# A patch embedding, attention and mixed feed-forward kernel on eight cores: the order of TensorE's work while the patches load, the variance column, and the store of the result

## The chip, the cores and the metric

The kernel runs on the 8 cores of one Trainium2 chip, each with 8 of the 64 images. No core waits for another. The metric is the device time of the slowest core, in microseconds. A core has five engines with their own instruction streams: TensorE (PE, the matmuls), VectorE (DVE), ScalarE (ACT), GpSimd (POOL) and SyncE (SP, which here only issues transfers). They meet by semaphores.

## The reference

```python
# x: 64 images, 4 x 96 x 96 -> 9 patches of 32 x 32 x 4 = 4096 values each
y = _layernorm(patches, ln1_g, ln1_b)
y = jnp.einsum('bnd,dk->bnk', y, W_proj) + b_proj      # 4096 -> 192
h = _layernorm(y, ln2_g, ln2_b)
...
h = h + attention(_layernorm(h))                       # 12 heads, 9 tokens, out1 - exp(lambda_p) * out2
h = h + ffn(_layernorm(h))                             # 192 -> 768 -> 192, tanh gelu, weights masked by alphas
```

The layer norm over the 4096 values of a patch needs each patch's mean and variance. Its result has 192 values for each of 576 tokens; a core computes 72 of them.

## The kernel before

A core has T = 72 tokens (8 images of 9). The 4096 values of a patch are NK = 32 slices of 128, one slice for each matmul of the projection; `project(k0, k1)` runs slices k0 to k1 - 1 and adds them up in the bank `Y`. Everything is f32, and an f32 matmul is two instructions in the profile.

The patches come in XC = 4 chunks of 8 slices (`x_in[c]`), the weights in 11 pieces (`PIECES`, `w_in[w]`: five of four slices, then six of two). SyncE issues them in turn: chunk 0, piece 0, chunk 1, piece 1, and so on to chunk 3 and piece 3, then the other pieces, then the weights of the later layers. ScalarE's queue issues the small inputs, among them `aff` (the scale and shift of the second layer norm, one row).

The mean and variance are not applied ahead of the projection. For each chunk VectorE multiplies by the gain (L469, `xg`), ScalarE squares the patches (L366, `xsq`), and VectorE adds halves (L472) and halves again (L473, `xsum`). TensorE's `patch_sums(c)` (L629) multiplies these sums by a matrix of 1/4096, which gives mean and mean square in the bank `STAT`. After chunk 3, VectorE forms the variance (L487 to L489), ScalarE its root (L374, L376), and VectorE corrects the last slices, those from LATE = 28 on (L491 to L500, `late_ok`), and forms two rows `mustd` (mean and deviation, L496, `mustd_ok`). With them `crows` (L503) and a matmul of two rows (L656) put the correction for the earlier slices into `Y` ahead of the last two slices.

The second layer norm needs eps times the variance of each token as a column (token on the partition). Before, TensorE turns the deviation row into a column (L650, into a spare column of `STAT`), VectorE copies it (L505) and squares it times EPS (L507). ScalarE adds it in the logarithm of L345.

`keep_warm(n)` is n matmuls of zeros (bf16, 128 x 512, L603) whose result nobody reads. TensorE's stream is an order written out by hand: a zeros block of `WARM_START`, the broadcast of `aff` to all tokens (L610, `aff_ps`), three more zeros, then projection, sums, the factors of the feed-forward mixing (L639, `CO_PS`) and the image masks of the attention (L643). What a stream has queued runs in this order and waits in this order. ScalarE's stream around `aff` is:

```python
            act.activation(xsq[:, 0], xr[:, 0], ACT.Square).then_inc(xsq_ok, 1)
            act.wait_ge(aff_ps, 1)
            act.activation(g2[:, :], AFF_PS[:, 0:HID], ACT.Copy).then_inc(g2_ok, 1)
            for c in range(1, XC):
                act.wait_ge(x_in[c], 16)
                act.activation(xsq[:, c], xr[:, c], ACT.Square).then_inc(xsq_ok, 1)
```

The result `res` (L593) lies in four strips of 32 partitions, of which 18 hold tokens. Four transfers store it, two issued by SyncE (L262), two by ScalarE (L439).

Of the kernel before, what the change touches and what calls it, by code (L numbers as in the profile page):

```python
# [25 lines left out]
ALU = mybir.AluOpType  # L26
# [3 lines left out]
CORES = 8  # L30
P = 128
BATCH, CH, IMG, PATCH = 64, 4, 96, 32
SIDE = IMG // PATCH
NTOK = SIDE * SIDE
BC = BATCH // CORES
T = BC * NTOK
# [27 lines left out]

WARM_START, WARM_LN2 = 9, 8

# [9 lines left out]
def build_program():  # L76
    nc = bass.Bass("TRN2", target_bir_lowering=False)

    def dram(name, shape, kind="ExternalInput"):
        return nc.dram_tensor(name, shape, F32, kind=kind).ap()  # L80
# [13 lines left out]
    w1_d = dram("w_out", [P, MT, HID])  # L94
    out_d = dram("out", [T, HID], kind="ExternalOutput")

# [5 lines left out]
    def sem(name):  # L102
        return ctx.enter_context(nc.semaphore(name))

    with ctx:
# [102 lines left out]
        var1_ok, std1_ok, mustd_ok = sem("var1_ok"), sem("std1_ok"), sem("mustd_ok")  # L208
        stdcol_ok, stdcol_used = sem("stdcol_ok"), sem("stdcol_used")
        early_ok, late_ok, crows_ok, z_ok = sem("early_ok"), sem("late_ok"), sem("crows_ok"), sem("z_ok")  # L210
# [26 lines left out]
        def _(sp):  # L237
# [22 lines left out]
            sp.wait_ge(res_ok, 1)  # L260
            for u in range(0, TG, 2):
                sp.dma_start(out_d[u * TU:(u + 1) * TU], res[u * STRIP:u * STRIP + TU, :]).then_inc(out_done, 16)  # L262
            sp.wait_ge(out_done, 16 * TG)

# [76 lines left out]
        def _(act):  # L341
# [91 lines left out]
            for m in range(MT):  # L433
                act.wait_ge(pre_ok, m + 1)
                act.activation(gT[:, m, :], pre[:, m, :], ACT.Gelu_apprx_tanh,  # L435
                               bias=b0[:, m:m + 1]).then_inc(gelu_ok, 1)
            act.wait_ge(res_ok, 1)
            for u in range(1, TG, 2):
                act.dma_start(out_d[u * TU:(u + 1) * TU], res[u * STRIP:u * STRIP + TU, :]).then_inc(out_done, 16)  # L439

        @block.vector
        def _(dve):
            n = [0]

            def step(ins):

                n[0] += 1
                ins.then_inc(dve_step, 1)
                dve.wait_ge(dve_step, n[0])
# [53 lines left out]
            dve.tensor_tensor(crows[r, :], Y[r, 0:HID], crow[r, :], ALU.add).then_inc(crows_ok, 1)  # L503
            dve.wait_ge(stdcol_ok, 1)
            dve.tensor_copy(sm[0:T, 30:31], STAT[0:T, 2 * T:2 * T + 1]).then_inc(stdcol_used, 1)  # L505
            dve.wait_ge(stdcol_used, 1)
            step(dve.tensor_scalar(sm[0:T, 31:32], sm[0:T, 30:31], sm[0:T, 30:31], EPS, ALU.mult, ALU.mult))  # L507

# [88 lines left out]
        def _(pe):  # L597
# [10 lines left out]
            pe.wait_ge(const_ok, CONSTS)  # L608
            pe.wait_ge(aff_in, 16)
            pe.matmul(AFF_PS, ones[0:1, 0:T], aff[:, :], start=True, stop=True).then_inc(aff_ps, 1)  # L610
            keep_warm(3)
            pe.wait_ge(gb_ok, 1)
# [20 lines left out]
            project(0, 4)  # L633
            patch_sums(0)
            keep_warm(1)
            project(4, 8)
            patch_sums(1)
            pe.wait_ge(mixr_ok, 1)
            pe.matmul(CO_PS, mix[:, 2 + NCO:2 + NCO + P], mixr[:, :], start=True, stop=True).then_inc(co_ps, 1)  # L639
            patch_sums(2)  # L640
            pe.wait_ge(far_ok, 1)
            for t in range(2):
                pe.matmul(S_PS[t], own_img, other_img, start=True, stop=False, skip_group_check=True)  # L643
            project(8, 12)
            keep_warm(1)
            project(12, 16)
            patch_sums(3).then_inc(stat_ok, 1)
            project(16, LATE).then_inc(early_ok, 1)
            pe.wait_ge(mustd_ok, 1)
            pe.matmul(STAT[0:T, 2 * T:2 * T + 1], mustd[RG:ROWS, :], ident[RG:ROWS, RG + 1:RG + 2], start=True,  # L650
                      stop=True).then_inc(stdcol_ok, 1)
            pe.wait_ge(late_ok, 1)
# [7 lines left out]
            pe.wait_ge(bo_ok, 1)  # L660
            pe.wait_ge(stdcol_used, 1)
            pe.matmul(H1_PS, ones[0:1, :], bo_c[:, :], start=True, stop=False, skip_group_check=True)
# [230 lines left out]
```

## Time and profile before

| | |
|---|---|
| median of 3 runs | 55.04 us (54.35, 55.04, 56.01) |
| profiled execution | 54.43 us |
| its spans, cores 0 to 7 | 49.4, 49.3, 49.2, 49.4, 48.8, 51.2, 49.1, 49.7 us |
| busy on core 5: PE, DVE, ACT, POOL | 43.3, 24.5, 17.0, 15.6 us |
| bytes moved by a core | 6.60 MB, 6.49 MB of it read |

A span runs from a core's first instruction to its last. The time of a run is longer than the longest span: here 54.43 against 51.2 us. Times in the rows are microseconds from the start of the core's span, unless marked ns. Matmuls are pipelined, so the durations of a group of matmuls in the timeline overlap the next group by some 0.1 to 0.2 us.

### The profile page before, as it was taken

The numbers are of one execution on the slowest core, as the hardware profiler recorded it, in microseconds if no ns is written. First come the engines' busy times: TensorE is split into PE (matmuls) and PEld (weight loads), VectorE is DVE, ScalarE is ACT, GpSimd is POOL, SyncE is SP. The second block draws the span as 40 slices with busy tenths as digits, with TensorE's granted clock in tenths as the row PEclk, the third lists the DMA queues.
The fourth block names the chain that finished last, engine by engine and source line by source line (L and its number), as shares of the span: only waits on it lengthen the run. The fifth ranks groups of instructions, "written<-read, shape, count | busy, mean of one in ns | idle before, by whom it ended". The sixth has DMA issues, their size and how long they took to land.

```text
span 51.2 us, 1069 instructions; the slowest of 8 cores (48.8 to 51.2 us)
## 1 busy us (share of the span) xinstructions
PE 43.3 (85%) x296; PEld 32.4 (63%) x296; DVE 24.5 (48%) x66; ACT 17.0 (33%) x50; POOL 15.6 (30%) x34
## 2 busy tenths in 40 slices
PE   0599979495199999999999999999999999999700
PEld 0233349194169789996554789977977346999400
DVE  0930773938696002688326517617784232472210
ACT  0810703105082000310006343384548038896000
POOL 3300744900000000070000164979899920000000
PEclk9999999999975599999999999999999999999999
DMA  0199889989999999999873100000000000000000
GB/s 0 20 271 162 214 244 325 265 268 335 342 261 289 348 279 221 239 223 229 187 191 116 50 11 0 0 6 13 0 0 0 0 0 0 0 0 0 0 19 25
DMA packets 3136, 6.60 MB, mean 129 GB/s; under 512 B 646, under 2 KB 1660, under 8 KB 3132
## 3 DMA queue, kind: packets, MB, share of 16 engines
q1 hardware_dynamic: 2694, 6.42, 47.2%
q10 hardware_dynamic: 438, 0.13, 1.5%
q8 instruction: 2, 0.03, 0.2%
q14 instruction: 2, 0.02, 0.1%
HBM read 6.49 MB, written 0.06 MB: 128 GB/s over the span
## 4 chain that ended last, share of the span: by engine, by line
PE 66%; DMA 17%; DVE 5%; SPq 3%; issue 2%; DVEq 0%
PE ps L622 19%; DMA xx<-x 17%; PE ps L786 7%; PE ps L603 6%; PE ps L680 6%; PE ps L741 5%; PE ps L794 4%; PE ps L750 3%; PE ps L629 2%; PE ps L720 2%; PE ps L711 2%; PE ps L765 2%; SPq L244 2%; SPq L240 2%; DVE half L472 2%
## 5 line engine op out<-in xcount | busy, mean ns | idle before, releaser
L622 PE MATMUL ps<-wp,xg 128*98 128x192 f32 (+1 forms) x64 | 13.2, 356 | 1.1 <-DMA wp<-w_patch 1.0
L622 PEld LDWEIGHTS ps<-wp,xg 128*98 128x98 f32 (+1 forms) x64 | 10.9, 179 | 3.1 <-issue 2.7
L603 PE MATMUL ps<-zeros 128*128 128x512 bf16 x26 | 8.6, 448 | 1.9 <-DVE ones L458 1.9
L603 PEld LDWEIGHTS ps<-zeros 128*128 128x128 bf16 x26 | 2.7, 114 | 5.6 <-issue 4.7
L469 DVE TENSOR_TENSOR xg<-xx,first 128x576 f32<-128x576 f32 x4 | 3.3, 836 | 4.8 <-DMA first<-ln_masks 2.5
L629 PE MATMUL ps<-xsum,meanw 128*128 128x144 f32 x16 | 2.7, 291 | 1.7 <-DVE xsum L473 1.7
L366 ACT ACTIVATE xx<-xx 128x576 f32<-128x576 f32 x3 | 2.0, 683 | 6.3 <-DMA xx<-x 6.3
L295 POOL TENSOR_TENSOR first<-first,co 128x6 f32<-128x6 f32 x1 | 0.2, 199 | 11.8 <-ACT co L378 11.8
L786 PE MATMUL ps<-hT,w 96*128 96x128 f32 x24 | 3.6, 291 | 0.0
L318 POOL TENSOR_TENSOR w<-w,co 96x384 f32<-96x384 f32 (+3 forms) x6 | 3.5, 611 | 0.0
L629 PEld LDWEIGHTS ps<-xsum,meanw 128*128 128x128 f32 x16 | 2.3, 190 | 1.8 <-issue 1.8
L786 PEld LDWEIGHTS ps<-hT,w 96*128 96x128 f32 x24 | 3.1, 188 | 0.5 <-issue 0.3
L680 PE MATMUL ps<-hT,wqkv_sb 96*128 96x128 f32 x24 | 3.2, 281 | 0.1
L680 PEld LDWEIGHTS ps<-hT,wqkv_sb 96*128 96x128 f32 x24 | 2.8, 192 | 0.4 <-issue 0.4
L472 DVE TENSOR_TENSOR half<-xx 128x576 f32<-128x576 f32 x4 | 3.1, 763 | 0.0
L741 PE MATMUL ps<-wo_c,vz 96*108 96x193 f32 x16 | 2.9, 326 | 0.0
L303 POOL TENSOR_SCALAR hn<-h,sm 72x192 f32<-72x192 f32 x1 | 0.8, 760 | 6.2 <-DVE sm L512 6.2
L741 PEld LDWEIGHTS ps<-wo_c,vz 96*108 96x108 f32 x16 | 2.6, 173 | 0.0
L329 POOL TENSOR_TENSOR vz<-vT,head_r 96x216 f32<-96x216 f32 x4 | 2.3, 601 | 0.6 <-ACT vT L403 0.6
L337 POOL TENSOR_TENSOR w<-w,co 128x288 f32<-128x288 f32 (+1 forms) x3 | 2.4, 825 | 0.0
L435 ACT ACTIVATE gT<-pre,first 128x128 f32<-128x128 f32 x6 | 2.0, 393 | 0.6 <-DVE pre L591 0.6
L487 DVE COPY st<-ps 128x144 f32<-128x144 f32 x1 | 0.3, 308 | 3.9 <-PE ps L629 3.9
(124 smaller groups left out, 62.9 us busy)
## 6 DMA issues: line engine op xcount, KB each, us to landing
wp<-w_patch SPq DMA_DIRECT2D x5, 384.0 KB, 9.5
xx<-x SPq DMA_DIRECT2D x4, 288.0 KB, 7.5
wp<-w_patch SPq DMA_DIRECT2D x6, 192.0 KB, 11.9
wqkv_sb<-wqkv SPq DMA_DIRECT2D x1, 720.0 KB, 15.0
w<-w_fc SPq DMA_DIRECT2D x1, 576.0 KB, 16.3
w<-w_out SPq DMA_DIRECT2D x1, 576.0 KB, 17.1
wo<-w_o SPq DMA_DIRECT2D x1, 144.0 KB, 12.2
mix<-mix_factors ACTq DMA_DIRECT2D x1, 45.0 KB
```

The source lines that it names most:

```text
L318: pool.tensor_tensor(v, v, co_w0[0:KH, :, s:s + 1].to_broadcast([KH, 2, b - a]), ALU.mult).then_inc(w0_ok, 1)
L329: pool.tensor_tensor(vz[:, t * TG + u:t * TG + u + 2], vT[:, t, u * TU:(u + 2) * TU].rearrange("p (u k) -> p u k", u=2).unsqueeze(2) .to_b ...
L337: pool.tensor_tensor(v, v, co_w1[:, r, :].unsqueeze(2).to_broadcast([P, MT, b - a]), ALU.mult).then_inc(w1_ok, 1)
L469: dve.tensor_tensor(xg[:, k0:k1, 0:T], xr[:, c], gain[:, k0:k1].unsqueeze(2).to_broadcast([P, XK, T]), ALU.mult).then_inc(xg_ok, 1)
L472: step(dve.tensor_tensor(half[:, c], xx[:, c, :, 0:XK // 2], xx[:, c, :, XK // 2:XK], ALU.add))
L603: pe.matmul(dst, zeros[:, 0:P], zeros[:, :], start=True, stop=True)
L622: last = pe.matmul(Y[0:rows_of, 0:HID], xg[:, k, 0:rows_of], wp[:, k, :], start=(k == 0), stop=(k == NK - 1), skip_group_check=True)
L629: last = pe.matmul(STAT[:, 0:2 * T], meanw[:, :], xsum[:, c, :, i, :], start=(c == 0 and i == 0), stop=(c == XC - 1 and i == 1))
L680: last = pe.matmul(dst, wqkv[:, k, c0 + g * P:c0 + (g + 1) * P], hT[:, k, :], start=(k == 0), stop=(k == 1))
L741: last = pe.matmul(VW_PS[i][0:JK, j * HM:(j + 1) * HM], vz[:, 2 * i + j].rearrange("d j k -> d (j k)"), wo_c[:, 2 * i // TG, :], start=Tru ...
L786: last = pe.matmul(FC_PS[m % len(FC_PS)], w0[:, k, m * P:(m + 1) * P], hT2[:, k, :], start=(k == 0), stop=(k == 1))
L794: return pe.matmul(FO_PS, gT[:, m, :], w1[:, m, :], start=False, stop=(m == MT - 1))
```

## The change

Five edits:

1. `WARM_START` is 12 instead of 9, and the three zeros behind the `aff` matmul are gone, so that twelve zeros stand in a row and the first weights follow.
2. The `aff` matmul stands behind the sums of chunk 0.
3. The sums of chunk 2 and the two mask matmuls stand behind slices 8 to 11 instead of ahead of them; the one zeros matmul that stood between slices 11 and 12 stands ahead of slice 8.
4. The variance column is one VectorE instruction (L499 of the changed kernel): it multiplies the variance, which every partition holds for all tokens, by EPS and by the unit matrix and adds along the row. The matmul L650, the copy L505, the square L507 and their two semaphores go.
5. `out` has 128 rows, and SyncE stores all of `res` with one transfer; the host picks the 72 rows of tokens.

```diff
-WARM_START, WARM_LN2 = 9, 8
+WARM_START, WARM_LN2 = 12, 8
...
-    out_d = dram("out", [T, HID], kind="ExternalOutput")
+    out_d = dram("out", [P, HID], kind="ExternalOutput")
...
             sp.wait_ge(res_ok, 1)
-            for u in range(0, TG, 2):
-                sp.dma_start(out_d[u * TU:(u + 1) * TU], res[u * STRIP:u * STRIP + TU, :]).then_inc(out_done, 16)
-            sp.wait_ge(out_done, 16 * TG)
+            sp.dma_start(out_d, res[:, :]).then_inc(out_done, 16)
+            sp.wait_ge(out_done, 16)
...
-            act.wait_ge(res_ok, 1)
-            for u in range(1, TG, 2):
-                act.dma_start(out_d[u * TU:(u + 1) * TU], res[u * STRIP:u * STRIP + TU, :]).then_inc(out_done, 16)
...
-            dve.wait_ge(stdcol_ok, 1)
-            dve.tensor_copy(sm[0:T, 30:31], STAT[0:T, 2 * T:2 * T + 1]).then_inc(stdcol_used, 1)
-            dve.wait_ge(stdcol_used, 1)
-            step(dve.tensor_scalar(sm[0:T, 31:32], sm[0:T, 30:31], sm[0:T, 30:31], EPS, ALU.mult, ALU.mult))
+            step(dve.scalar_tensor_tensor(out=st1[0:T, 2, :], in0=st1[0:T, 3, :], scalar=EPS, in1=ident[0:T, 0:T],
+                                          op0=ALU.mult, op1=ALU.mult, accum_out=sm[0:T, 31:32]))
...
             pe.wait_ge(const_ok, CONSTS)
-            pe.wait_ge(aff_in, 16)
-            pe.matmul(AFF_PS, ones[0:1, 0:T], aff[:, :], start=True, stop=True).then_inc(aff_ps, 1)
-            keep_warm(3)
             pe.wait_ge(gb_ok, 1)
...
             project(0, 4)
             patch_sums(0)
+            pe.wait_ge(aff_in, 16)
+            pe.matmul(AFF_PS, ones[0:1, 0:T], aff[:, :], start=True, stop=True).then_inc(aff_ps, 1)
             keep_warm(1)
             project(4, 8)
             patch_sums(1)
             pe.wait_ge(mixr_ok, 1)
             pe.matmul(CO_PS, mix[:, 2 + NCO:2 + NCO + P], mixr[:, :], start=True, stop=True).then_inc(co_ps, 1)
+            keep_warm(1)
+            project(8, 12)
             patch_sums(2)
             pe.wait_ge(far_ok, 1)
             for t in range(2):
                 pe.matmul(S_PS[t], own_img, other_img, start=True, stop=False, skip_group_check=True)
-            project(8, 12)
-            keep_warm(1)
             project(12, 16)
             patch_sums(3).then_inc(stat_ok, 1)
             project(16, LATE).then_inc(early_ok, 1)
             pe.wait_ge(mustd_ok, 1)
-            pe.matmul(STAT[0:T, 2 * T:2 * T + 1], mustd[RG:ROWS, :], ident[RG:ROWS, RG + 1:RG + 2], start=True,
-                      stop=True).then_inc(stdcol_ok, 1)
             pe.wait_ge(late_ok, 1)
```

TensorE from the start to the sums of chunk 1, before. L603 is a zeros matmul, L610 the broadcast of `aff`, L622 the projection, L629 the sums of a chunk:

```order
L603 MATMUL ps<-zeros 128x512 x9
L610 MATMUL ps<-aff,ones 72x384
L603 MATMUL ps<-zeros 128x512 x3
L622 MATMUL ps<-wp,xg 98x192 x4
L629 MATMUL ps<-xsum,meanw 128x144 x2
L603 MATMUL ps<-zeros 128x512
L622 MATMUL ps<-wp,xg 98x192 x4
L629 MATMUL ps<-xsum,meanw 128x144 x2
```

The same stretch of the changed kernel, where these lines are L596, L626, L612 and L619:

```order
L596 MATMUL ps<-zeros 128x512 x12
L612 MATMUL ps<-wp,xg 98x192 x4
L619 MATMUL ps<-xsum,meanw 128x144 x2
L626 MATMUL ps<-aff,ones 72x384
L596 MATMUL ps<-zeros 128x512
L612 MATMUL ps<-wp,xg 98x192 x4
L619 MATMUL ps<-xsum,meanw 128x144 x2
```

The broadcast of `aff` moved from between the zeros to behind the sums of chunk 0.

TensorE from the mixing factors (L639) to the last slices and the correction rows (L656), before. L643 is the masks, L650 the variance column:

```order
L639 MATMUL ps<-mixr,mix 128x30
L629 MATMUL ps<-xsum,meanw 128x144 x2
L643 MATMUL ps<-far 128x216 x2
L622 MATMUL ps<-wp,xg 98x192 x4
L603 MATMUL ps<-zeros 128x512
L622 MATMUL ps<-wp,xg 98x192 x4
L629 MATMUL ps<-xsum,meanw 128x144 x2
L622 MATMUL ps<-wp,xg 98x192 x12
L650 MATMUL ps<-ident,mustd 72x1
L622 MATMUL ps<-wp,xg 72x192 x2
L656 MATMUL ps<-crows,mustd 72x192
```

And in the changed kernel, where the mixing factors are L631, the masks L637 and the correction rows L646:

```order
L631 MATMUL ps<-mixr,mix 128x30
L596 MATMUL ps<-zeros 128x512
L612 MATMUL ps<-wp,xg 98x192 x4
L619 MATMUL ps<-xsum,meanw 128x144 x2
L637 MATMUL ps<-far 128x216 x2
L612 MATMUL ps<-wp,xg 98x192 x4
L619 MATMUL ps<-xsum,meanw 128x144 x2
L612 MATMUL ps<-wp,xg 98x192 x12
L612 MATMUL ps<-wp,xg 72x192 x2
L646 MATMUL ps<-crows,mustd 72x192
```

Four slices and a zeros matmul moved ahead of the sums of chunk 2, and the matmul of the column is gone.

## Rows read from the trace of the kernel before

**Rows 1.** Spans and mean granted TensorE clock of two cores.
```profile
core 5: 51.2 us, clock 0.967
...
core 7: 49.7 us, clock 1.000
```

**Rows 2.** Chain of waits of core 5: start us, length us, what.
```profile
2.92 8.68 DMA xx<-x
...
20.07 3.90 PE ps L622 x24
...
25.60 0.80 PE ps L622 x4
```

**Rows 3.** Timeline of TensorE on core 5: start us, length us, group [idle before <-releaser].
```profile
1.88 3.38 PE L603 MATMUL ps<-zeros 128*128 128x512 bf16 x9 [1.88 <-DVE ones L458]
5.23 0.83 PE L610 MATMUL ps<-aff,ones 1*72 1x384 f32 x2
...
7.13 1.51 PE L622 MATMUL ps<-wp,xg 128*98 128x192 f32 x8 [0.31 <-DMA wp<-w_patch]
...
13.94 0.73 PE L629 MATMUL ps<-xsum,meanw 128*128 128x144 f32 x4 [1.74 <-DVE xsum L473]
...
14.98 2.88 PE L622 MATMUL ps<-wp,xg 128*98 128x192 f32 x8
...
23.90 0.28 PE L650 MATMUL ps<-ident,mustd 2*72 2x1 f32 x2
```

**Rows 4.** Core 5, stretch 16 to 18 us: busy by engine (instructions), PEclk, DMA, GB/s.
```profile
16.00:18.00 2.00, 2.00 (x7) 1.62 (x7) 0.27 (x1) 0.00 (x0) 0.00 (x0) 0.50 1.01 330
```

**Rows 5.** Timeline of TensorE on core 0, columns as in rows 3.
```profile
5.80 1.55 PE L610 MATMUL ps<-aff,ones 1*72 1x384 f32 x2
...
8.54 2.68 PE L622 MATMUL ps<-wp,xg 128*98 128x192 f32 x8
...
17.75 0.65 PE L629 MATMUL ps<-xsum,meanw 128*128 128x144 f32 x4
```

**Rows 6.** Timeline of TensorE on core 7.
```profile
5.80 1.23 PE L610 MATMUL ps<-aff,ones 1*72 1x384 f32 x2
...
14.05 0.73 PE L629 MATMUL ps<-xsum,meanw 128*128 128x144 f32 x4 [1.71 <-DVE xsum L473]
...
14.99 1.54 PE L622 MATMUL ps<-wp,xg 128*98 128x192 f32 x8
```

**Rows 7.** Timeline of VectorE on core 5.
```profile
9.41 0.74 DVE L472 TENSOR_TENSOR half<-xx 128x576 f32<-128x576 f32 x1
...
15.81 0.46 DVE L473 TENSOR_TENSOR xsum<-half 128x288 f32<-128x288 f32 x1
...
23.57 0.46 DVE L500 TENSOR_TENSOR xg<-xg,shift 128x288 f32<-128x288 f32 x1
...
26.50 0.36 DVE L511 BATCH_NORM_STATS2 sm<-ps 72x6 f32<-72x192 f32 x1 [1.42 <-PE ps L622]
```

**Rows 8.** Timeline of ScalarE on core 5.
```profile
6.16 0.33 ACT L363 ACTIVATE g<-ps 72x192 f32<-72x192 f32 x1 [0.32 <-PE ps L610]
8.48 0.68 ACT L366 ACTIVATE xx<-xx 128x576 f32<-128x576 f32 x1 [1.99 <-DMA xx<-x]
```

**Rows 9.** Issue and landing of weight piece 3 on core 5.
```profile
L244 SPq DMA_DIRECT2D wp<-w_patch x1: 1169/1169/1169, 4.6 to 4.6; - x1
...
DMA to landing us min/median/max: 11.3/11.3/11.3
```

**Rows 10.** Issue and landing of the last weight piece on core 5.
```profile
L244 SPq DMA_DIRECT2D wp<-w_patch x1: 475/475/475, 11.0 to 11.0; - x1
...
DMA to landing us min/median/max: 12.5/12.5/12.5
```

**Rows 11.** The stores of the result on core 5: ns min/median/max, first and last start.
```profile
L262 SPq DMA_DIRECT2D out<-res x2: 329/354/379, 48.9 to 49.2; - x2
```

**Rows 12.** Waits of SyncE on core 5: total us, times, longest.
```profile
SPq L263 <- DMA out<-res: 1.3, 1, 1.3
```

More of the change, by code:

```diff
@@ L208, in build_program @@
         var1_ok, std1_ok, mustd_ok = sem("var1_ok"), sem("std1_ok"), sem("mustd_ok")
-        stdcol_ok, stdcol_used = sem("stdcol_ok"), sem("stdcol_used")
         early_ok, late_ok, crows_ok, z_ok = sem("early_ok"), sem("late_ok"), sem("crows_ok"), sem("z_ok")
@@ L660, in _ @@
             pe.wait_ge(bo_ok, 1)
-            pe.wait_ge(stdcol_used, 1)
             pe.matmul(H1_PS, ones[0:1, :], bo_c[:, :], start=True, stop=False, skip_group_check=True)
@@ L891 @@
     r = run_bass_kernel_spmd(build_program(), in_maps, core_ids=list(range(CORES)))
-    return np.concatenate([r.results[c]["out"].reshape(BC, NTOK, HID) for c in range(CORES)])
+    return np.concatenate([r.results[c]["out"].reshape(TG, STRIP, HID)[:, 0:TU].reshape(BC, NTOK, HID) for c in range(CORES)])
```

## The prediction

> **What bounds the kernel now.** I read the spans of the cores first: the run counts its slowest core, and that is core 5 with 51.2 us, 1.5 us behind the next, core 7 with 49.7 [rows 1]; the rest end at 48.8 to 49.4. So the question is what core 5 has that the others lack, and then what the others would show once that is gone. The chain of waits of core 5 is TensorE work from 13.94 us to the end; what stands ahead of it is the load of patch chunk 2, 8.68 us long [rows 2]. From the last weights of the projection (25.60, [rows 2]) to the end core 5 takes 25.6 us, and the change touches nothing there but the store. Everything of interest lies before 26 us.
>
> TensorE's timeline on core 5 shows it. The nine zeros take 3.38 us, so the clock rose from 1.2 to 2.4 GHz inside them; the weights of k 0 to 3 start late for want of their load (idle 0.31); then, after the work on chunk 1, TensorE stands idle 1.74 us in one piece for the sums of chunk 2; and the eight matmuls of L622 behind that take 2.88 us where the same eight took 1.51 before [rows 3]. The granted clock of 16 to 18 us is 0.50, the lower level [rows 4]. So the idle wait costs twice: 1.74 us, and 1.4 us or more of slow matmuls after it. Core 7 had a wait of 1.71 us at the same place and its eight matmuls still took 1.54 [rows 6]: a wait of this size makes the clock fall on some cores and not on others, and the slowest of eight is nearly sure to be one where it fell.
>
> The other six rise late: the aff matmul takes 1.55 us on core 0 (0.83 on core 5), and the first eight of L622 take 2.68, so the clock is low to about 11 us [rows 3, 5]. On the two cores that rose early the rise came before or inside the aff matmul; on the six others TensorE did zeros, then a matmul with one row of input, then zeros again, and the clock stayed low.
>
> **The change, part by part.**
>
> *Order of chunk 2.* The projection of k 8 to 11 needs only chunk 1 and weight piece 2; it now stands ahead of the sums of chunk 2. On core 5 it fills 1.3 us of the wait (eight matmuls like the 1.51 row, which pipelined add 1.30).
>
> *Aff matmul moved.* It stood ahead of everything, where 0.83 to 1.55 us of it delayed the first weights, and now comes behind the sums of chunk 0. ScalarE waits for it at L363, in order, and queued behind that wait are the squares of chunks 1 to 3, which VectorE needs for the half sums. On core 5: first weights at 7.13 as before, since their load binds; four k's and the sums of chunk 0 end at 8.9, aff at 9.7 (0.76 pipelined); L363 0.33 and the square 0.68 [rows 8] end at 10.8 instead of 9.16; VectorE's 0.74 + 0.46 [rows 7] and their gaps put the sums of chunk 1 at 12.2 instead of 10.7. TensorE, done with k 4 to 7 at 11.4, then waits 0.9 us for them. So part of the wait comes back one place earlier. It is made up: VectorE idles between chunks now, its chunk 2 ends at 14.3 instead of 13.8 and chunk 3 at 16.3 to 16.5, against 16.27 [rows 7].
>
> *What is late next.* TensorE then has k 8 to 11 from 13.1 (weights) to 14.4, sums of chunk 2 and masks to 15.2. Weight piece 3 was issued at 4.6 and took 11.3 us [rows 9]: 15.9, so k 12 to 15 run 16.05 to 17.35, and the last sums end at 17.85. Before they started at 19.42 and ended at 20.07 [rows 2, 3]. Gain 2.2 us there.
>
> *Variance column.* L650's matmul (0.28 us, at 23.90 [rows 3]) goes. The weights of LATE stood behind it and now start when VectorE's L500 is done, 24.03 [rows 7], plus 0.1 for the hand-over, instead of after 24.18 plus the same 0.1: gain 0.15. The VectorE operation that replaces it handles 72 columns; L500 with 288 takes 0.46, so it takes at most about that and a read of the accumulator; before L511 VectorE idled 1.42 us [rows 7]. It costs nothing as long as that cover stands, 0.3 to 0.5 us if it were gone.
>
> *End of the projection.* 17.85 plus the 5.53 from 20.07 to 25.60 minus 0.15 gives 23.2 for the last two k's. But their weight piece was issued at 11.0 and took 12.5 us [rows 10]: 23.5, plus 0.1. So they start at 23.6 instead of 25.60, **gain 2.0 us**; the loads take the remaining 0.4.
>
> *Twelve zeros in one block.* On core 5 they end near 5.9 and TensorE idles to 7.13, 1.2 us instead of 0.31: a cost only if the clock falls for it. Of two waits of over 1.7 us one did that and one did not [rows 3, 6], and this one is shorter, so I take nothing and leave the case to rival D. On cores like 0 they run unbroken to 7.2 (1.88 plus twelve of 0.44), and the first weights follow at once instead of at 8.54 [rows 5]: 1.3 us, whatever the clock does. If the aff matmul is what kept the clock low there, it now rises by the end of the block. Bounds: nothing, and 1.7 us (an estimate: half the stretch from 7.6 to 11 us, since work takes half the time at the upper level). Their weights of k 12 to 15 bind then, as on core 5, and the last sums end near 17.4 instead of 18.4 [rows 5].
>
> The page "TensorE: Matmul & The Clock Gate" of the Trainium skill (section "What's actually happening") says that the low-clock start costs under 1% of a typical span. By that rule all clock terms together would be worth at most 0.5 us here (an estimate, 1% of the span). The rows disagree: 2.88 against 1.51 us is 1.4 us in one group on core 5.
>
> *Store.* Now SP and ACT issue two each (0.33 and 0.38 us on SP), the second behind the first, and SP then waits 1.3 us [rows 11, 12]. One transfer of 128 rows issues in about 0.4. Gain 0.2; the bounds are 0.35 (a whole issue) and a loss of 0.15, since 128 rows are written where 72 were. I take 0.2, because the second issue is certain to go.
>
> **Sum.** Core 5: 51.2 - 2.0 - 0.2 = 49.0 us. The others must only stay below that. Core 7 must lose 0.7 of its 49.7: 0.35 from column and store, and its last sums, which ended at 18.5, now end near 17.5 (weights and ScalarE's block), so it ends near 48.4. The profiled run took 54.43 us with a span of 51.2, 3.2 outside; 49.0 gives **52.2 us**. The median of the runs shown is 55.04, 0.6 above the profiled run, and its runs spread from 54.35 to 56.01. I give the after half of that excess, since part of it should be the same fall of the clock in a worse place: **52.5 us**.
>
> **Rivals.**
>
> *B, the clock rises no earlier on the six.* The four k's, sums and aff at the low level from 7.2 end near 11.7, ScalarE's block then puts VectorE's chunk 3 at 18.3 and the last sums at 18.9, against 18.4 on core 0. Minus 0.35 they end at 49.5: 54.43 - 1.7 = 52.7, with the excess 53.0. For it: they had it low that long before. Against: full zeros right up to the weights.
>
> *D, the clock falls on some core all the same.* Idle time is cut up (1.2, 0.9, 0.8 us), not gone. If it falls at 14.7 as now, k 12 to 15 and the sums end at 19.0: core 5 gains 0.9 + 0.15 + 0.2, span 49.9, time 53.1 to 53.4.
>
> *E, the excess outside core 5 counts.* If the run is set by late starts more than by the slowest span, only the others' 1.3 us are gained: 53.7 from the median. The spans alone can't exclude it.
>
> *C, slower: ScalarE blocked behind a cold aff matmul.* Place: L363. If the clock is still low at 13 us on a core whose first weights land at 7.7, then four k's 2.6, sums 1.0, aff 1.55 end at 12.9; L363 and the square at 13.95; VectorE's three chunks at 15.3, 17.4 and 19.6; last sums 20.6 instead of 18.5. That core ends at 49.7 + 2.1 - 0.35 = 51.4 or 54.6 to 55.3 us in all, and 3.9 more if the twelve k's behind run low too (58.5). It decides from a rise later than 13 us; the latest now is about 11 [rows 5].
>
> **Chances.** Forecast 0.60, D 0.15, B 0.10, E 0.08, C 0.05, and 0.02 for a column that is no longer covered or another mishap, near no change. Range: 51.6 (loads of the slowest core half a microsecond earlier, store at its best) to 54.1 (E with the spread of the runs). About 2% is what a measurement of this kernel can tell from no change, so faster means under 53.9: 0.83, from the forecast, B, most of D and half of E; same 0.13; slower 0.04.
>
> **What would show it.** Right: no core idles over 1.3 us between 9 and 16 us, and no granted clock of 0.5 after the rise; the first weights start at 7.2 on most cores; L363 near 10 us with the squares behind it; the last sums end at 17 to 18 us on all cores; the last two k's start within 0.2 us of their load; the matmul of the column is gone and VectorE still idles about 1 us before L511; spans of 48 to 49. Wrong: a core with a fallen clock at 14 to 18 us (D), aff at 1.5 us (B, C), sums of chunk 3 held by VectorE later than 17 us (C), or spans of 49 with a time over 53.5 (E).

## The result, and the profile after

| | before | after |
|---|---|---|
| median of the runs | 54.75 us (4 runs, 54.35 to 56.01) | 51.54 us (4 runs, 51.19 to 52.66) |
| profiled execution | 54.43 us | 51.59 us |
| its longest span (core 5) | 51.2 us | 49.6 us |
| time outside that span | 3.23 us | 1.99 us |

The ratio is 0.940, 95% interval 0.923 to 0.957: faster. The forecast was 52.5 with a range from 51.6 to 54.1, so the time came out 0.06 us below the range. The change built again (after_again, below) gave 51.75 (50.71 to 52.34). Some executions are slower because the cores of one die are; ratios and their intervals leave those runs out, so a ratio need not be that of two medians.

Spans and mean granted TensorE clock of all cores after the change; compare [rows 1]:

```profile
core 0: 48.9 us, clock 1.000
core 1: 48.8 us, clock 0.998
core 2: 48.6 us, clock 1.000
core 3: 48.1 us, clock 1.000
core 4: 49.1 us, clock 1.000
core 5: 49.6 us, clock 1.000
core 6: 47.7 us, clock 1.000
core 7: 48.3 us, clock 1.000
```

The lowest mean clock is 0.998, against 0.967 on core 5 before. The slowest core fell by 1.6 us, the others by 0.8 on average.

Timeline of TensorE on core 5 after the change; compare [rows 3]. L596 is the zeros, L612 the projection, L619 the sums, L626 `aff`:

```profile
1.88 4.62 PE L596 MATMUL ps<-zeros 128*128 128x512 bf16 x12 [1.88 <-DVE ones L453]
6.63 1.51 PE L612 MATMUL ps<-wp,xg 128*98 128x192 f32 x8
7.98 0.65 PE L619 MATMUL ps<-xsum,meanw 128*128 128x144 f32 x4
8.57 0.86 PE L626 MATMUL ps<-aff,ones 1*72 1x384 f32 x2
...
10.22 1.51 PE L612 MATMUL ps<-wp,xg 128*98 128x192 f32 x8 [0.47 <-DMA wp<-w_patch]
11.99 0.73 PE L619 MATMUL ps<-xsum,meanw 128*128 128x144 f32 x4 [0.26 <-DVE xsum L468]
...
13.54 1.51 PE L612 MATMUL ps<-wp,xg 128*98 128x192 f32 x8 [0.46 <-DMA wp<-w_patch]
...
16.34 1.51 PE L612 MATMUL ps<-wp,xg 128*98 128x192 f32 x8 [0.51 <-DMA wp<-w_patch]
17.69 0.65 PE L619 MATMUL ps<-xsum,meanw 128*128 128x144 f32 x4
...
23.05 0.84 PE L612 MATMUL ps<-wp,xg 128*72 128x192 f32 x4 [0.34 <-DMA wp<-w_patch]
...
24.34 0.84 PE L612 MATMUL ps<-wp,xg 128*72 128x192 f32 x4
```

The idle piece of 1.74 us is gone. In its place stand four of 0.26 to 0.51 us ahead of the last sums, three of them for weights, and the eight matmuls at 16.34 take 1.51 where they took 2.88. The chain of waits of core 5 now leads to the projection's slices 28 and 29 through a weight load alone, and from there TensorE's own work follows without a wait:

```profile
10.37 12.54 DMA wp<-w_patch
...
23.05 0.84 PE ps L612 x4
23.89 0.47 PE ps L646 x2
24.36 0.82 PE ps L612 x4
```

Core 0, one of those that rose late; compare [rows 5]:

```profile
1.87 4.97 PE L596 MATMUL ps<-zeros 128*128 128x512 bf16 x12 [1.87 <-DVE ones L453]
7.50 1.51 PE L612 MATMUL ps<-wp,xg 128*98 128x192 f32 x8 [0.66 <-DMA wp<-w_patch]
...
9.43 0.86 PE L626 MATMUL ps<-aff,ones 1*72 1x384 f32 x2
...
12.86 0.73 PE L619 MATMUL ps<-xsum,meanw 128*128 128x144 f32 x4 [0.87 <-DVE xsum L468]
...
17.33 0.65 PE L619 MATMUL ps<-xsum,meanw 128*128 128x144 f32 x4
...
22.37 0.84 PE L612 MATMUL ps<-wp,xg 128*72 128x192 f32 x4 [0.49 <-DVE xg L495]
```

Its clock rose inside the zeros, and `aff` takes 0.86 where it took 1.55. Its last sums start 0.4 earlier than before. What it then waits for is VectorE's correction of the last slices, not the loads.

What the spans don't show is the time outside them. The profile has queues for loads of instructions. I read "q8 instruction" as that of TensorE, because idle waits added to TensorE's stream alone move its loads (pad_before, below); a load on it is some 16 KB (three are counted as 0.05 MB). DMA queues of core 5 before, from 51 to 55 us, where the span ends at 51.2:

```profile
q8 instruction: 1, 0.02, 1.8%
q14 instruction: 1, 0.01, 0.5%
```

The q8 load starts at 53.77, 2.6 us behind the end of the span. On core 5 after, from 45 to 50 us, where the span ends at 49.6 (it starts at 46.9):

```profile
q1 hardware_dynamic: 144, 0.10, 6.0%
q8 instruction: 1, 0.02, 1.1%
```

In the profile before, cores 1, 3, 5 and 7 have this load about 2.6 us behind their span, and cores 0, 2, 4 and 6 do not show it at all. After, all eight have it 2.7 to 3.2 us ahead of the end of the span. The q14 load, of another queue, starts about 1.5 us behind the end of the span on every core of both kernels, so it does not tell them apart. The time outside the longest span went from 3.23 to 1.99 us, which is 1.24 of the 2.84 us by which the profiled executions differ.

### The profile page after: what moved, and what is told of

It is laid out like the page before. It is cut to its first block, busy times and chain, and to the rows that moved or that the text cites. A ratio compares the mean times of both kernels' runs of the same rounds, so it can differ in the third digit from the quotient of the medians.

```text
span 49.6 us, 1058 instructions; the slowest of 8 cores (47.7 to 49.6 us)
## 1 busy us (share of the span) xinstructions
PE 42.5 (86%) x294; PEld 31.1 (63%) x294; DVE 24.2 (49%) x66; ACT 17.0 (34%) x50; POOL 14.5 (29%) x34
## 3 DMA queue, kind: packets, MB, share of 16 engines
q1 hardware_dynamic: 2784, 6.49, 49.2%
## 4 chain that ended last, share of the span: by engine, by line
PE 48%; DMA 25%; SPq 18%; issue 2%; DVE 1%; DVEq 0%
DMA wp<-w_patch 25%; SPq L243 13%; PE ps L775 7%; PE ps L669 6%; PE ps L596 6%; PE ps L730 5%; SPq L239 5%; PE ps L783 4%; PE ps L612 3%; PE ps L739 3%; PE ps L709 2%; PE ps L700 2%; PE ps L754 2%; PE ps L721 1%; PE ps L651 1%
## 5 line engine op out<-in xcount | busy, mean ns | idle before, releaser
L612 PE MATMUL ps<-wp,xg 128*98 128x192 f32 (+1 forms) x64 | 12.0, 331 | 2.2 <-DMA wp<-w_patch 2.0
L612 PEld LDWEIGHTS ps<-wp,xg 128*98 128x98 f32 (+1 forms) x64 | 9.7, 162 | 4.3 <-issue 4.3
L596 PE MATMUL ps<-zeros 128*128 128x512 bf16 x26 | 8.8, 465 | 1.9 <-DVE ones L453 1.9
L596 PEld LDWEIGHTS ps<-zeros 128*128 128x128 bf16 x26 | 2.9, 119 | 6.3 <-issue 5.5
L619 PE MATMUL ps<-xsum,meanw 128*128 128x144 f32 x16 | 2.7, 291 | 0.3 <-DVE xsum L468 0.3
L619 PEld LDWEIGHTS ps<-xsum,meanw 128*128 128x128 f32 x16 | 2.3, 190 | 0.5 <-issue 0.5
```

Of the source, the lines that this page charges most:

```text
L596: pe.matmul(dst, zeros[:, 0:P], zeros[:, :], start=True, stop=True)
L612: last = pe.matmul(Y[0:rows_of, 0:HID], xg[:, k, 0:rows_of], wp[:, k, :], start=(k == 0), stop=(k == NK - 1), skip_group_check=True)
L619: last = pe.matmul(STAT[:, 0:2 * T], meanw[:, :], xsum[:, c, :, i, :], start=(c == 0 and i == 0), stop=(c == XC - 1 and i == 1))
```

## Experiments

Over 31 runs of the kernel before, the longest span of a run has a median of 51.5 (49.7 to 54.2), the median over all cores and runs (the middle core, below) is 49.3, and the time outside is 2.10 to 3.57 with a median of 3.10. For the changed kernel these are 49.5, 48.8, and 1.96 to 1.99. The first four kernels below have 7 runs of before beside them, with a median of 54.45.

**store_alone**: before, with edit 5 alone.

```diff
-            for u in range(0, TG, 2):
-                sp.dma_start(out_d[u * TU:(u + 1) * TU], res[u * STRIP:u * STRIP + TU, :]).then_inc(out_done, 16)
-            sp.wait_ge(out_done, 16 * TG)
+            sp.dma_start(out_d, res[:, :]).then_inc(out_done, 16)
+            sp.wait_ge(out_done, 16)
...
-            act.wait_ge(res_ok, 1)
-            for u in range(1, TG, 2):
-                act.dma_start(out_d[u * TU:(u + 1) * TU], res[u * STRIP:u * STRIP + TU, :]).then_inc(out_done, 16)
```

> The kernel before with only the store changed (one transfer of 128 rows by SyncE). What the profile after leaves open is the time outside the longest span: 54.43 - 51.2 = 3.2 us before, 51.59 - 49.6 = 2.0 us after. Theory S: ScalarE's late stores or the number of stores make the difference, so here the time outside the span is 2.0 us, the spans fall by 0.3 us (landing 1.7 us after the issue began, against 1.9 to 2.0), and the run is 1.3 to 1.6 us faster than before. Theory R: the removed semaphores or the shorter streams of the other edits make it; then the time outside stays 3.2 us and the run gains 0.2 to 0.3 us.

53.22 us (52.69 to 53.83), ratio 0.976 (0.959 to 0.994), which is not clear of 2%; 2.19 to 3.08 outside the longest span. The store does not bring the time outside down to 2.0: theory S fell. Inside the span it is worth more than forecast. `res` starts at 47.15 and takes 0.42 on core 5 here, and the span ends at 49.6, 2.0 us behind it:

```profile
47.15 0.42 DVE L589 SCALAR_TENSOR_TENSOR res<-ps,hn 128x192 f32<-128x192 f32 x1 [1.67 <-PE ps L790]
```

In before the same stretch of core 5 is 2.4 us (span 51.2):

```profile
48.36 0.42 DVE L593 SCALAR_TENSOR_TENSOR res<-ps,hn 128x192 f32<-128x192 f32 x1 [1.67 <-PE ps L794]
```

So the store gains 0.4, and the middle core, at 48.9 against 49.3, says the same.

**no_store**: after, without edit 5.

```diff
-            sp.dma_start(out_d, res[:, :]).then_inc(out_done, 16)
-            sp.wait_ge(out_done, 16)
+            for u in range(0, TG, 2):
+                sp.dma_start(out_d[u * TU:(u + 1) * TU], res[u * STRIP:u * STRIP + TU, :]).then_inc(out_done, 16)
+            sp.wait_ge(out_done, 16 * TG)
...
+            act.wait_ge(res_ok, 1)
+            for u in range(1, TG, 2):
+                act.dma_start(out_d[u * TU:(u + 1) * TU], res[u * STRIP:u * STRIP + TU, :]).then_inc(out_done, 16)
```

> The kernel after with the old four transfers. Theory S: the time outside the span is 3.2 us again, the spans of 48 to 49.6 us become about 0.3 us longer, and the run is 1.4 us slower than the kernel after, near 53.0, 1.7 to 2 us faster than before. Theory R: outside stays 2.0 us and the run is near 51.8.

53.51 us (52.20 to 53.92), with only 1.92 to 2.00 outside. The short time outside comes without the store. The middle core is at 49.2 against 48.8, as 0.4 for the store would have it. The longest spans (50.2 to 52.0) lie 2 us above those of after, though a clock fell on only one core in four runs. In the execution with a profile the longest core (5, at 50.2) waited 1.35 and 0.60 us for weights; for the other three runs that part is not explained.

**zeros_aff_alone**: before, with edits 1 and 2.

```diff
-WARM_START, WARM_LN2 = 9, 8
+WARM_START, WARM_LN2 = 12, 8
...
-            pe.wait_ge(aff_in, 16)
-            pe.matmul(AFF_PS, ones[0:1, 0:T], aff[:, :], start=True, stop=True).then_inc(aff_ps, 1)
-            keep_warm(3)
...
             project(0, 4)
             patch_sums(0)
+            pe.wait_ge(aff_in, 16)
+            pe.matmul(AFF_PS, ones[0:1, 0:T], aff[:, :], start=True, stop=True).then_inc(aff_ps, 1)
```

> The kernel before with only twelve zeros in a row and the aff matmul behind the sums of chunk 0. The clock rises inside the zeros on every core (the zeros take under 5.33 us). TensorE then runs ahead of the loads everywhere and waits for the sums of chunk 2, up to 2.5 us in one piece, since ScalarE's squares are also late. Theory F (the clock falls after such waits): the granted clock falls on most cores, their matmuls of slices 8 to 15 run at half speed, and the slowest core stays at 51 to 52 us, so the run gains nothing: 54 to 55.5. Theory G (the early rise is what pays): spans of 49.5 and a run near 53.

55.56 us (55.19 to 56.75): slower than the 54.45 beside it. Every core is warm early and then stands idle twice. Core 3, TensorE (L619 is the projection here, L626 the sums):

```profile
12.73 0.73 PE L626 MATMUL ps<-xsum,meanw 128*128 128x144 f32 x4 [0.68 <-DVE xsum L473]
...
14.63 1.25 PE L626 MATMUL ps<-xsum,meanw 128*128 128x144 f32 x4 [1.03 <-DVE xsum L473]
...
16.28 2.42 PE L619 MATMUL ps<-wp,xg 128*98 128x192 f32 x8
```

The clock fell after 0.68 and 1.03 us of idle time with 1 us of work between. Cores 0 and 5 had 0.64 or 0.74 and then 1.03 and kept it, and so did core 2 with 0.94 and 1.03. Over the five runs, three cores in a run show a fallen clock (2.0 in the 7 runs of before beside it, 1.35 in all 31), and the longest span has a median of 53.3. The load is still behind the end on the odd cores, and 2.12 to 3.39 are outside.

**sums2_alone**: before, with edit 3.

```diff
+            keep_warm(1)
+            project(8, 12)
             patch_sums(2)
...
-            project(8, 12)
-            keep_warm(1)
             project(12, 16)
```

> The kernel before with only slices 8 to 11 ahead of the sums of chunk 2. The cores that rise early lose their wait of 1.7 us and no core shows a granted clock of 0.5 at 14 to 18 us: the slowest span falls from 51.2 to that of the late risers, 49.4 or a little less, run near 52.8 with 3.2 us outside. If the falls came from something else than this wait, one core stays above 50.5 and the run at 54.

53.23 us (51.64 to 54.09), 1.93 to 1.99 outside, and no core with a fallen clock in any run. The same edit that fills the wait thus also moved the load of instructions: it starts 3.0 us ahead of the end of core 5's span. That core, at 52.1 us the slowest, is held by late weights:

```profile
14.29 1.51 PE L622 MATMUL ps<-wp,xg 128*98 128x192 f32 x8 [0.60 <-DMA wp<-w_patch]
...
17.66 1.51 PE L622 MATMUL ps<-wp,xg 128*98 128x192 f32 x8 [1.08 <-DMA wp<-w_patch]
...
22.87 0.86 PE L622 MATMUL ps<-wp,xg 128*98 128x192 f32 x4 [0.54 <-DMA wp<-w_patch]
```

The next four kernels have 7 other runs of before beside them, with a median of 54.07.

**no_sums2**: after, without edit 3 (the diff above, reversed).

> The kernel after with the sums of chunk 2 and the masks back ahead of slices 8 to 11. By the run with edits 1 and 2 alone, which was slower than before, TensorE runs ahead of the loads on every core, waits about 2 us for the sums of chunk 2, the granted clock falls to 0.5 on some cores, and the slowest span is 51 to 53 us. Theory A: edits 1 and 2 pay only together with edit 3. The time outside the span tells the second matter apart. Runs with edit 3 all had 1.9 to 2.0 us outside, those without it 2.1 to 3.5, with a load of TensorE's instructions behind the end. If edit 3 itself decides this, here it is 2.1 to 3.5 and the run near 55; if the place of the program does, it may be 2.0 and the run near 54.

55.13 us (54.94 to 56.33). Core 0, TensorE:

```profile
12.39 0.73 PE L619 MATMUL ps<-xsum,meanw 128*128 128x144 f32 x4 [0.94 <-DVE xsum L468]
...
14.29 1.30 PE L619 MATMUL ps<-xsum,meanw 128*128 128x144 f32 x4 [1.03 <-DVE xsum L468]
...
15.98 2.88 PE L612 MATMUL ps<-wp,xg 128*98 128x192 f32 x8
```

The clock is down on six of eight cores in this execution, and 4.5 in a run on average. The load is behind the end again on three odd cores, and 2.12 to 3.33 are outside. Edits 1 and 2 depend on edit 3: without it the change is a loss.

**pad_before**: before, with 16 waits in TensorE's stream that are already fulfilled.

```diff
             keep_warm(WARM_START)
+            for _ in range(16):
+                pe.wait_ge(const_ok, 1)
```

> The kernel before with 16 waits more in TensorE's stream, behind the first zeros, all on a semaphore that has long reached its value: nothing is computed or ordered anew, TensorE's program is 1 KB longer. Theory I (the time outside the longest span is a load of TensorE's instructions that falls behind the end of the program, and depends on where the program's pieces end): this load moves ahead of the end, shows at 44 to 46 us of the span, the time outside falls from 3.2 to 2.0 us and the run is 0.8 to 1.2 us faster than before, 53.4. Theory N: the load is not what the time outside is made of; the run is as before or 0.1 us slower. The waits cost at most 0.05 us each while TensorE is early, and stand where it waits for loads anyway.

53.76 us (52.05 to 54.62), and 1.95 to 2.02 outside in all four runs. Nothing is computed otherwise. The page counts three q8 loads for the slowest core instead of two, and on core 5 the third starts 3.8 us ahead of the end of its span. DMA queues of the slowest core, core 4:

```profile
q8 instruction: 3, 0.05, 0.4%
```

So the time outside hangs on where this load falls. The spans stay those of before or a little longer (median of the longest 51.8, against 51.4 in the runs beside it), so only part of the gain is seen in the time: 0.3 us.

**g2_behind_squares**: after, with ScalarE's copy of `aff` behind all squares.

```diff
             act.activation(xsq[:, 0], xr[:, 0], ACT.Square).then_inc(xsq_ok, 1)
-            act.wait_ge(aff_ps, 1)
-            act.activation(g2[:, :], AFF_PS[:, 0:HID], ACT.Copy).then_inc(g2_ok, 1)
             for c in range(1, XC):
                 act.wait_ge(x_in[c], 16)
                 act.activation(xsq[:, c], xr[:, c], ACT.Square).then_inc(xsq_ok, 1)
+            act.wait_ge(aff_ps, 1)
+            act.activation(g2[:, :], AFF_PS[:, 0:HID], ACT.Copy).then_inc(g2_ok, 1)
```

> The kernel after with ScalarE's wait for the aff matmul and its copy put behind the squares of all four chunks. The sums of chunk 1 are then ready at 10.7 instead of 11.9 to 12.7 us, and TensorE's wait for them (0.26 to 0.94 us on the eight cores) goes. Theory D: the weight pieces bind behind it, so the last sums start within 0.2 us of now (16.1 to 17.7) and the run changes by less than 0.3 us. Theory H: the hold-up of ScalarE is on the path of the slowest core; then the last sums come 0.5 us earlier and so does the end. The wait for slices 8 to 11 becomes up to 1 us longer in one piece; if the clock falls for that, a core shows 0.5 and the run is slower by 1 us.

51.61 us (50.59 to 52.83), the same as after. Core 0, TensorE:

```profile
11.79 0.65 PE L619 MATMUL ps<-xsum,meanw 128*128 128x144 f32 x4
...
15.97 1.51 PE L612 MATMUL ps<-wp,xg 128*98 128x192 f32 x8 [0.49 <-DMA wp<-w_patch]
```

The wait of 0.87 us for the sums of chunk 1 is gone, as the forecast's step on ScalarE's block has it, and slices 12 to 15 still start at 15.97 (15.95 after), now for their weights. The block costs nothing there because the load binds behind it. It is not free on every core: the middle core is at 48.3 against 48.8. But the slowest core, which sets the time, is held by weights. Core 5, at 50.8 us:

```profile
14.48 1.51 PE L612 MATMUL ps<-wp,xg 128*98 128x192 f32 x8 [2.20 <-DMA wp<-w_patch]
```

It stood idle for 2.20 us in one piece, longer than core 5 of before, and its clock did not fall.

**no_column**: after, without edit 4 (matmul, copy and square of the column are back).

```diff
             pe.wait_ge(mustd_ok, 1)
+            pe.matmul(STAT[0:T, 2 * T:2 * T + 1], mustd[RG:ROWS, :], ident[RG:ROWS, RG + 1:RG + 2], start=True,
+                      stop=True).then_inc(stdcol_ok, 1)
...
```

> The kernel after with the variance column by TensorE again (one matmul, a copy and a square). From the trace of after: where VectorE's L495 binds, TensorE idles 0.4 to 0.5 us in front of the slices from LATE on, so the matmul of the column, 0.2 us, would stand inside this wait on all cores where the loads or VectorE bind: spans up by 0 to 0.15 us, run within 0.2 us of after. If the column's matmul waits for mustd and the hand-over adds to the wait, 0.3 us. TensorE's program is 320 bytes longer, so the time outside the span may move.

51.76 us (51.58 to 52.48), ratio to before 0.961 (0.954 to 0.968). The edit's own gain can't be told from nothing: the middle core is at 48.5 against 48.8. But the load is back behind the end on the odd cores (2.6 us behind it on core 5), and 2.39 to 3.18 are outside the longest span. The time itself is no longer for it (51.54 and 51.75 for the changed kernel), since the longest spans happened to be short here, 49.1 to 49.4, and in all four runs were those of even cores.

The next four kernels have 7 runs of before with a median of 54.21 beside them. **after_again**, that is the changed kernel with nothing but two spaces in a line added, took 51.75 us, ratio 0.967 (0.943 to 0.990).

> The changed kernel once more, to have its time, its spans and its time outside the span on the chip of the runs beside it. Expected: 51.3 to 52.0 us, spans of 48 to 49.6 with one core now and then at 50.5, 2.0 us outside the longest in every run.

Its time outside is 1.94 to 2.03: the place of the load is kept from build to build.

**aff_first**: after, with `aff` between nine and three zeros as before.

```diff
-WARM_START, WARM_LN2 = 12, 8
+WARM_START, WARM_LN2 = 9, 8
...
             pe.wait_ge(const_ok, CONSTS)
+            pe.wait_ge(aff_in, 16)
+            pe.matmul(AFF_PS, ones[0:1, 0:T], aff[:, :], start=True, stop=True).then_inc(aff_ps, 1)
+            keep_warm(3)
...
             patch_sums(0)
-            pe.wait_ge(aff_in, 16)
-            pe.matmul(AFF_PS, ones[0:1, 0:T], aff[:, :], start=True, stop=True).then_inc(aff_ps, 1)
```

> The kernel after with the aff matmul between nine and three zeros again, so edits 3, 4 and 5 without 1 and 2. Theory of the prediction: the aff matmul in the midst of the zeros keeps the clock low, so on most cores the first eight matmuls of the projection take 2.3 to 2.7 us again and the clock rises only at 10 to 11 us; those cores start the last sums at 17.8 instead of 17 us and end 0.7 us later, run 52.0 to 52.6. Rival: the rise depends on the core's phase alone; then half of the cores rise within the zeros, the aff matmul costs its 0.8 to 1.5 us, which the wait for the first weights hides, and the run is within 0.3 us of after.

52.66 us (50.81 to 54.42). Five of eight cores rise late again. Core 0, TensorE (L603 is `aff`, L615 the projection, L622 the sums):

```profile
5.80 1.55 PE L603 MATMUL ps<-aff,ones 1*72 1x384 f32 x2
...
8.54 2.38 PE L615 MATMUL ps<-wp,xg 128*98 128x192 f32 x8
...
17.15 0.65 PE L622 MATMUL ps<-xsum,meanw 128*128 128x144 f32 x4
```

The last sums start at 17.15, where they started at 17.33 with the early rise. Twelve unbroken zeros do bring the clock up early, but loads and statistics bind behind, so the rise itself gives no time on this core. Nor does it over all eight: the last sums start at 16.9 us on average here and at 17.0 in after. Two runs of four had a core at 51.7 or 52.4 with a fallen clock (after and after_again had one such run of four each, with the core at 50.7 and 50.4). That the early rise guards against such runs is not shown by so few.

**g2_and_zeros**: g2_behind_squares with three more zeros to cover the waits for weights. Against g2_behind_squares:

```diff
-            keep_warm(1)
+            keep_warm(4)
             project(8, 12)
```

> The kernel after with ScalarE's copy of the aff result behind the squares (as in the run of that edit alone) and three zeros matmuls more ahead of slices 8 to 11, 0.66 us of work laid into the wait for weight piece 2. With the copy alone spans fell to 47.5 to 48.6 on most cores and one core now and then stayed at 49.6 to 50.8. If falls of the clock made those, the zeros remove them: slowest span 48.6 to 49.2, run 50.6 to 51.2. If late loads made them, the run is as that of the copy alone, 51.6, and the zeros cost up to 0.3 us on cores whose loads are early.

52.32 us (52.07 to 53.31), ratio to before 0.990 (0.983 to 0.998); longest spans 50.1 to 51.3. No clock fell, and none fell without them either. The middle core is 0.45 us later than in g2_behind_squares: the zeros only take time.

**order_only**: before, with one zeros matmul moved ahead of slices 8 to 11, nothing added.

```diff
+            keep_warm(1)
             project(8, 12)
-            keep_warm(1)
             project(12, 16)
```

> The kernel before with the one zeros matmul between slices 11 and 12 moved ahead of slice 8: the same instructions in number and kind, nothing else changed. Computing time as before (0.22 us of zeros in another place), spans 49 to 52. What is open is whether the time outside the span depends on the length of TensorE's program alone. If on length alone, it stays at 2.1 to 3.5 us and the run at 54.1 to 54.8. If a change of order in the stream is enough, as edit 3 alone did at equal length, it is 2.0 us in every run and the run near 53.4.

53.83 us (53.39 to 55.02); ratio 1.021 (1.008 to 1.034), so if anything slower; two clocks fell in a run on average. The move gives no time by itself, and yet the time outside is 1.97 to 2.02. The program has as many instructions as before, so it is not its length alone that places the load.

The last four kernels have 9 runs of before with a median of 54.66 beside them.

**pad_no_column** and **pad_after**: the 16 waits put into no_column and into after.

> The kernel after with the column by TensorE, which had 2.4 to 3.2 us outside the longest span, with 16 idle waits more in TensorE's stream. Theory I (where the pieces of TensorE's program end decides): the last load moves ahead of the end as in the kernel before with 16 waits, 2.0 us outside, run 51.2. Otherwise 2.4 to 3.2 us as without the waits.

> The kernel after with 16 idle waits more in TensorE's stream. If more length only moves the last load earlier, it stays ahead of the end and 2.0 us outside; if any change of the program deals anew, it may fall behind the end, 3.2 us outside and the run 1.2 us slower. The computing itself is as in after.

no_column's time outside falls from 2.39 to 3.18 to 1.98 to 2.03 (52.01 us, two runs), and after's stays at 2.02 (52.47, two runs). Neither time differs from its own kernel's by more than runs spread.

**pad4_before** and **pad64_before**: before with 4 and with 64 such waits.

> The kernel before with 4 idle waits. Order_only, with no instruction more, had 2.0 us outside. If small changes deal anew, either 2.0 or 3.2 us; if length decides with a threshold between 4 and 16, 3.2 us.

> The kernel before with 64 idle waits. If length decides, the last load comes still earlier than with 16 (which had it 3.6 to 3.8 us ahead of the end), some 45 instructions earlier, and 2.0 us outside. The waits themselves cost at most 0.05 us each, 3 us, of which some lies in the wait for the first weights, so the span may be up to 2 us longer.

With four, the load starts 1.12 to 1.25 us behind the end of the span on all cores, and yet only 1.91 to 1.94 are outside (54.13 us). So a load 1.2 us behind the end is hidden by whatever fills these 2 us on every kernel, and one 2.6 behind is not. With 64 (8 runs), 1.92 to 2.00 are outside, but all spans are 51.6 to 53.5 and the time is 55.31: the waits are no longer free. They hold TensorE for 3.2 us ahead of the `aff` matmul (at 9.04 on core 0, for 5.80 before), and five clocks are down in a run on average.

## Why the prediction was wrong, and where it was right

**The step that failed** is the last term of the sum: "The profiled run took 54.43 us with a span of 51.2, 3.2 outside; 49.0 gives 52.2". The 3.2 were taken as a constant. They measured 1.99, a miss of 1.24 us. The span went the other way by half of that (49.6 for 49.0), so the forecast missed by less than the term did. With 3.23 us outside, 49.6 would have given 52.8 for the profiled execution. A second, smaller term failed too: the forecast added 0.3 for the excess of the median over the profiled run, and the median came out 0.05 below it. Together: 1.2 plus 0.35 less 0.6 for the span are the 0.96 us between 52.5 and 51.54. That the time fell only 0.06 below the range is luck; the range had no room for a change of the 3.2 at all. Two parts were behind the 3.2: some 2.0 us that every kernel of this study has, and 1.2 that go with a load of TensorE's instructions behind the end. Shown: in 48 runs of the eleven kernels whose profile has the load ahead of the end on all cores, 1.92 to 2.04 us are outside; in 48 runs of the five kernels that have it 2.6 behind on some, 2.10 to 3.57; 16 idle waits or the order of one matmul take it away, and taking edit 4 back restores it. That the load itself holds up the end is inferred from this and from pad4_before; no run moves the load without touching TensorE's program.

The cores on which the load is late fit too. Of 14 runs of before in which an odd core was the longest, 12 have 3.0 us or more outside; of 7 in which an even core was longer than every odd one by 1.0 or more, 6 have 2.12 to 2.19. The runs record spans, not this load, so that is a correlation beside one profile. Those 2.12 to 2.19 are still 0.1 to 0.2 above the other kernels' 1.92 to 2.04, which the load does not account for.

The page "Runtime: NRT & Kernel Launch" of the Trainium skill (section "Instruction fetch mechanics") says that instructions are refilled in blocks of 16 KiB while the program runs, and that the cost of crossing a block is mostly hidden. The size agrees with the rows (three loads are 0.05 MB). The cost does not where the load falls behind the end: 1.2 us more are outside then.

**Order of chunk 2: right.** The wait of 1.74 us and the eight matmuls of 2.88 are gone; sums2_alone, with no fallen clock in 4 runs, and no_sums2, with 4.5 in a run, show that this edit does it.

**ScalarE blocked: right, with no effect on the time.** Forecast: L363 and the square end at 10.8, sums of chunk 1 at 12.2, idle 0.9. Measured on core 5: 10.42, 11.99, and 0.26 behind 0.47 for weights; on core 0, 0.87. Timeline of ScalarE on core 5; compare [rows 8]:

```profile
9.52 0.33 ACT L361 ACTIVATE g<-ps 72x192 f32<-72x192 f32 x1 [4.16 <-PE ps L626]
9.75 0.67 ACT L364 ACTIVATE xx<-xx 128x576 f32<-128x576 f32 x1
```

**What is late next: right in kind.** Weight piece 3 binds slices 12 to 15 at 16.34 (forecast 16.05), and the last sums end at 18.2 (17.85). The gain there is 1.9 us for 2.2.

**End of the projection: mis-sized by 0.8 us.** Forecast 23.6, bound by the last weight piece; measured 24.36 in the chain of waits, bound by the last piece but one: it landed at 22.9 and the matmuls that it held, with the correction rows, fill the time up to 24.36. The last piece landed at 24.2, and no wait stands in front of its matmuls. Before, these two landed at 22.3 and 23.5, and the prediction took the 23.5 over. The gain is 1.2 us for 2.0. Loads differ by such amounts between executions, and the range had room for it on that side.

**Variance column: right as far as it can be seen.** The operation and its read take 0.23 and 0.08, and 1.78 us of idle time cover them. VectorE on core 5:

```profile
23.26 0.23 DVE L499 SCALAR_TENSOR_TENSOR st<-st,ident 72x72 f32<-72x72 f32 x1
23.42 0.08 DVE L499 DVE_READ_ACCUMULATOR st<-st,ident 72x1 f32 x1
25.28 0.36 DVE L504 BATCH_NORM_STATS2 sm<-ps 72x6 f32<-72x192 f32 x1 [1.78 <-PE ps L612]
```

**Zeros: right on the clock, over-sized on its worth.** It rose early on all eight cores, so rival B is refuted. The forecast had 1 us on core 0's last sums (18.4 to 17.4); they start 0.4 earlier, and aff_first without the early rise has them no later. On core 5 the twelve zeros ended at 6.50 and not at 5.9, and the first weights followed at 6.63, so the wait of 1.2 us that the forecast had there did not arise. The 2.88 us that the prediction sets against the rule of a low-clock start under 1% belong to a later fall of the clock. The start is what aff_first varies, and there the late rise moved no last sums.

**Store: 0.4 instead of 0.2**, just outside the bounds of 0.15 lost and 0.35 gained. DMA issue on core 5, with its size and its time to landing; compare [rows 11, 12]:

```profile
out<-res SPq DMA_DIRECT2D x1, 96.0 KB, 1.7
```

It starts at 47.65 and issues in 0.36. From the end of `res` to the end of the span are 2.0 us instead of 2.4.

**The rivals.** D (a fallen clock all the same) did not hold in the profiled execution but did in one run of four, which took 52.66. C did not happen: the `aff` matmul took 0.86 us on all eight cores. E (spans of 49 with a time over 53.5) is refuted, and its idea was right with the wrong sign: there is an excess that the spans do not show, and the change took it away.

## What to carry to other kernels

Before a span is turned into a time, ask what lies outside it, and whether the change can move it: in a kernel of 50 us, the part outside the spans, which goes with where the last load of instructions falls, was 1.2 us of the 2.8 between the two profiled executions. A wait after which the clock falls is worth filling first; edits that make an engine warm earlier but leave it waiting (zeros_aff_alone, no_sums2) lose time. When two kernels that differ by one edit are compared, look at spans and at the time outside apart, or an edit is credited with what its place in the stream did.

## What the runs showed of the hardware

- A load of 16 KB of TensorE's instructions 2.6 us behind the end of the span goes with up to 3.6 us outside, one at 1.12 to 1.25 us or ahead of the end with 1.9 to 2.0. On the kernel before only the odd cores had it. What decides its place stays open: 4 and 16 added waits move it, and so does order alone.
- The granted clock fell after 1.74 us of idle time on one core, after 0.94 and 1.03 us with work between on others, and on some cores with the same waits not at all. It stayed up after 2.20 us in one piece on core 5 of g2_behind_squares. So a wait of this size can cost the clock and need not; what decides it stays open.
- One store of 128 rows (96 KB) landed 1.7 us after its issue and ended the span 0.4 us sooner than four of 18 rows on two queues.
